# Attention and a top-1 expert layer on one core: logits by expert, choices turned and fetched through memory

### Which function is being tuned?

```python
xn = layernorm(x)                                    # x [4, 512, 128]
k, v = split((xn @ w_kv_down) @ w_kv_up); q = xn @ w_q
y = softmax(causal(q k^T / 8)) v;  attn = y @ w_out
logits = xn @ Wg.T;  top1 = argmax(logits)           # 8 experts
xhat = layernorm(xn)
for e in range(8):
    h = gelu((xhat * ln_scale[e] + ln_bias[e]) @ W1[e] + b1[e])
    ffn += (top1 == e) * (h @ W2[e] + b2[e])
out = x + attn + ffn
```

### Which lines change?

The logits are computed with experts on the partitions, one sequence a step in steps 6 to 9, in three passes of 512 columns; the biases of the hidden layer get step 10. VectorE copies the logits to a buffer; transfers write them to memory and read them back with tokens on the partitions. VectorE chooses at step 13. The choices are written to memory, read back as rows for the second layer's bias, and read again for each expert as rows broadcast to its 32 hidden units. The transposes of the choices and the matmul that expanded them are left out, and the multiplication reads the fetched rows. The second bias holds high and low halves on 16 partitions and takes one pass instead of two.

```diff
--- before
+++ after
...
@@ -80,13 +81,13 @@
         ones = sb("ones", [P, 1])
-        expand = sb("expand", [E, E * HID], F32R)
         order = sb("order", [P, E])
...
                           (("stats", [NT, 6]), ("mv", [NT, 2]), ("nrm", [4, NT])))
-        logit = sb("logit", [P, NT, E])
+        logit = sb("logit", [P, E, NT])
         wg_parts = sb("wg_parts", [P, 2, E], F32R)
-        pick = sb("pick", [P, NT, E])
+        pick = sb("pick", [P, E, NT])
         best = sb("best", [P, 2, NT])
...
@@ -106,7 +106,13 @@
         maskT = mask_t[:]
-        b2_parts = (xh[0:E, PAIRS * C:(PAIRS + 1) * C], xh[0:E, (PAIRS + 1) * C:(PAIRS + 2) * C])
+        b2_parts = (xh[0:2 * E, PAIRS * C:(PAIRS + 1) * C], xh[0:2 * E, (PAIRS + 1) * C:(PAIRS + 2) * C])
+        by_expert = xhat[0:E, :, :].rearrange("e t c -> e (t c)")
+        chosen = [PR[1][1][:, 0:G * T].rearrange("p (g t) -> p g t", g=G), PT[0][:, 0:G, :], PT[0][:, G:2 * G, :],
+                  PT[1][:, 0:G, :]]
+        logits_dram = nc.dram_tensor("logits_dram", [E, TOK], F32).ap()
+        picks_dram = nc.dram_tensor("picks_dram", [E, TOK], F32).ap()
...
@@ -185,7 +192,9 @@
-        FOLDING, LOGITS, ROOT_STEP = {3: 1, 4: 2, 5: 3}, range(6, 14), 19
+        FOLDING, LOGITS, ROOT_STEP = {3: 1, 4: 2, 5: 3}, range(6, 11), 19
+        CHOOSING, STATS = 13, 14
...
@@ -251,6 +260,17 @@
+                if r == 1:
+                    sp.wait_ge(v_logit, B)
+                    sp.dma_start(logits_dram, by_expert).then_inc(d_lt, 16)
+                    sp.wait_ge(d_lt, 16)
+                    sp.dma_start(logit[:], logits_dram.rearrange("e (p j) -> p e j", j=NT)).then_inc(d_logit, 16)
+                    sp.wait_ge(v_pick, 1)
+                    sp.dma_start(picks_dram.rearrange("e (p j) -> p e j", j=NT), pick[:]).then_inc(d_pick, 16)
+                    sp.wait_ge(d_pick, 16)
+                    for h in range(2):
+                        sp.dma_start(mask_t[h * E:(h + 1) * E, :].bitcast(F32), picks_dram).then_inc(d_mask, 16)
             for q in range(2):
@@ -260,6 +280,15 @@
                 sp.dma_start(x_again[b].rearrange("p (t c) -> p t c", c=C), x_v[:, b * TT:(b + 1) * TT, :]).then_inc(d_xa[b], 16)
+            for b in range(B):
+                if b == 0:
+                    sp.wait_ge(s_t, 5 * UNITS)
+                if b == 1:
+                    sp.wait_ge(s_y, UNITS)
+                for e in range(E):
+                    g, p = e // (E // G), e % (E // G) * HID
+                    sp.dma_start(chosen[b][p:p + HID, g, :],
+                                 picks_dram[e:e + 1, b * T:(b + 1) * T].to_broadcast([HID, T])).then_inc(d_chosen[b], 16)
             for n, (b, t0, t1, _) in enumerate(PARTS):
@@ -284,18 +313,14 @@
                                     fill=BIG, base=0, pattern=[[-1, P]], channel_multiplier=1).then_inc(g_const, 1)
-            wide = scratch[0:E, 0:E * HID]
-            ordered(nc.gpsimd.memset(wide, 0.0))
-            ordered(nc.gpsimd.affine_select(out=wide.rearrange("e (f h) -> e f h", f=E),
-                                            in_=wide.rearrange("e (f h) -> e f h", f=E),
-                                            compare_op=ALU.not_equal, fill=1.0, base=0,
-                                            pattern=[[-1, E], [0, HID]], channel_multiplier=1))
-            nc.gpsimd.tensor_copy(expand[:], wide).then_inc(g_const, 1)
+            ordered(nc.gpsimd.memset(below[:], -1.0))
+            nc.gpsimd.affine_select(out=below[:], in_=below[:], compare_op=ALU.is_ge, fill=0.0, base=-E,
+                                    pattern=[[0, 1]], channel_multiplier=1)
             nc.gpsimd.memset(ones[:], 1.0)
...
             last.then_inc(g_const, 1)
-            pool.wait_ge(g_const, 4)
+            pool.wait_ge(g_const, 3)
...
@@ -590,15 +615,15 @@
-                dve.wait_ge(v_logit, NT // 2)
-                ordered(nc.vector.tensor_reduce(best[:, 0, :], logit[:], mybir.AxisListType.X, ALU.max))
-                ordered(nc.vector.tensor_tensor(pick[:], logit[:], best[:, 0, :].unsqueeze(2).to_broadcast([P, NT, E]),
-                                                ALU.is_ge))
-                ordered(nc.vector.tensor_tensor(pick[:], pick[:], order[:].unsqueeze(1).to_broadcast([P, NT, E]),
+                dve.wait_ge(d_logit, 16)
+                tops = [best[:, m, :].unsqueeze(1).to_broadcast([P, E, NT]) for m in range(2)]
+                by_token = [part[:].rearrange("p e t -> p t e") for part in (logit, pick)]
+                ordered(nc.vector.tensor_reduce(best[:, 0, :], by_token[0], mybir.AxisListType.X, ALU.max))
+                ordered(nc.vector.tensor_tensor(pick[:], logit[:], tops[0], ALU.is_ge))
+                ordered(nc.vector.tensor_tensor(pick[:], pick[:], order[:].unsqueeze(2).to_broadcast([P, E, NT]),
                                                 ALU.mult))
-                ordered(nc.vector.tensor_reduce(best[:, 1, :], pick[:], mybir.AxisListType.X, ALU.max))
-                nc.vector.tensor_tensor(pick[:], pick[:], best[:, 1, :].unsqueeze(2).to_broadcast([P, NT, E]),
-                                        ALU.is_ge).then_inc(v_pick, 1)
+                ordered(nc.vector.tensor_reduce(best[:, 1, :], by_token[1], mybir.AxisListType.X, ALU.max))
+                nc.vector.tensor_tensor(pick[:], pick[:], tops[1], ALU.is_ge).then_inc(v_pick, 1)
@@ -670,13 +695,8 @@
                 dve.wait_ge(p_logit, n + 1)
-                if n == 0:
-                    nc.vector.tensor_copy(bias_h[:], bx[:, 2 * P:2 * P + G])
-                halves = bx[:, P:P + 4 * E].rearrange("p (t h e) -> p t h e", t=2, h=2)
-                low = best[:].rearrange("p a t -> p (a t)")[:, 0:2 * E].rearrange("p (t e) -> p t e", t=2)
-                ordered(nc.vector.tensor_copy(low, halves[:, :, 1, :]))
-                nc.vector.tensor_tensor(logit[:, 2 * n:2 * n + 2, :], halves[:, :, 0, :], low,
-                                        ALU.add).then_inc(v_logit, 1)
+                dst, src = (by_expert[:, n * T:(n + 1) * T], bx[0:E, :]) if n < B else (bias_h[:], bx[:, 0:G])
+                nc.vector.tensor_copy(dst, src).then_inc(v_logit, 1)
@@ -692,7 +712,9 @@
                     low_weights()
-                n = u - LOGITS[-1] - 1
+                if u == CHOOSING:
+                    choose()
+                n = u - STATS
                 if n == 0:
...
@@ -734,23 +754,21 @@
             nc.vector.tensor_tensor(w2_parts[1], w2_sb[:], w2_parts[0].bitcast(F32), ALU.subtract)
-            nc.vector.tensor_tensor(b2_parts[1], b2_sb[:], b2_parts[0].bitcast(F32), ALU.subtract).then_inc(v_w, 1)
+            nc.vector.scalar_tensor_tensor(out=b2_parts[1], in0=b2_parts[0].bitcast(F32), scalar=below[:, 0:1],
+                                           in1=b2_sb[:], op0=ALU.mult, op1=ALU.add).then_inc(v_w, 1)
             for n in range(2):
...
             step(UNITS, ROUND, ROUNDS - 1, scores=False, more=False)
-            for b in range(B):
-                dve.wait_ge(p_maskT, b + 1)
-                nc.vector.tensor_copy(maskT[:, b * T:(b + 1) * T], kbank[b % 2][0:E, :]).then_inc(v_maskT, 1)
             for n in range(2, 4):
...
                 b, g = n // G, n % G
-                dve.wait_ge(p_exp, n + 1)
+                dve.wait_ge(d_chosen[b], 16 * E)
                 dve.wait_ge(a_hid, n + 1)
                 c = gT[:, g, b * T:(b + 1) * T]
-                nc.vector.tensor_tensor(c, ebank[n % 2][:], c, ALU.mult).then_inc(v_gm, 1)
+                nc.vector.tensor_tensor(c, chosen[b][:, g, :], c, ALU.mult).then_inc(v_gm, 1)
                 split_low(n + 4)
@@ -793,19 +811,19 @@
-            def logits(tiles):
-                for n, t in enumerate(tiles):
-                    c, at = slice(t * P, (t + 1) * P), P + 2 * n * E
-                    mm(bx[:, at:at + 2 * E].rearrange("p (h e) -> p h e", h=2), xh[:, c], wg_parts[:], start=True, stop=False)
-                    last = mm(bx[:, at:at + E], xl[:, c], wg_parts[:, 0, :], start=False, stop=True)
+            def logits(b):
+                c = slice(b * T, (b + 1) * T)
+                for n, (m, xx) in enumerate(((0, xh), (1, xh), (0, xl))):
+                    last = mm(bx[0:E, :], wg_parts[:, m, :], xx[:, c], start=n == 0, stop=n == 2)
                 last.then_inc(p_logit, 1)
...
                 for g in range(G):
-                    c = dst[:, 2 * P + g:2 * P + g + 1]
+                    c = dst[:, g:g + 1]
                     mm(c, w1b.rearrange("p e h -> p (e h)")[:, g * P:(g + 1) * P], ones[:, 0:1], start=True, stop=False)
-                    mm(c, b1_rows[:], ident[0:G, g:g + 1], start=False, stop=True)
+                    last = mm(c, b1_rows[:], ident[0:G, g:g + 1], start=False, stop=True)
+                last.then_inc(p_logit, 1)
@@ -818,10 +836,10 @@
                     n = u - LOGITS[0]
-                    if n == 0:
-                        pe.wait_ge(v_cols, 1)
+                    if n < B:
+                        logits(n)
```

(44 more changed lines are left out.)

### What did one profiled run look like?

How to read it: one execution, slowest core, us unless ns; L and a number is a source line. 1 busy time by engine, 2 the same in 40 slices (tenths; PEclk the granted TensorE clock), 3 DMA queues, 4 the chain that set the end, 5 groups by cost and what they waited for, 6 DMA issues and landing times.

```text
span 378.3 us, 7578 instructions
## 1 busy us (share of the span) xinstructions
PE 361.4 (96%) x2580; PEld 268.7 (71%) x2580; DVE 313.6 (83%) x1054; ACT 265.6 (70%) x790; POOL 301.6 (80%) x300
## 2 busy tenths in 40 slices
PE   3679999999999999999999999999999999999996
PEld 2457777777777777777777777777777776645774
DVE  4866888888888888899999999999999888566983
ACT  2466788767777777777777777777777788726781
POOL 2399999887888888899999999999999899411441
PEclk9978999999999999999999999999999999999999
DMA  8200000001000000010000000300000001200001
GB/s 232 83 0 3 2 0 3 0 30 55 3 2 0 2 1 3 29 55 2 2 3 2 0 3 28 113 1 3 2 0 2 3 0 50 63 2 0 28 28 56
DMA packets 11497, 8.42 MB, mean 22 GB/s; under 512 B 1570, under 2 KB 10308, under 8 KB 11460
## 3 DMA queue, kind: packets, MB, share of 16 engines
q1 hardware_dynamic: 10884, 7.49, 6.3%
q10 hardware_dynamic: 576, 0.46, 0.4%
HBM read 4.54 MB, written 1.05 MB: 15 GB/s over the span
## 4 chain that ended last, share of the span: by engine, by line
PE 88%; DVE 5%; ACT 3%; DMA 1%; POOL 1%; issue 1%; ACTq 0%; DVEq 0%; POOLq 0%
PE by L877 19%; PE s L860 18%; PE pt L868 14%; PE bx L831 7%; PE bx L837 6%; PE by L846 6%; PE by L868 4%; PE pt L1032 2%; PE pt L1038 2%; PE pt L1033 2%; PE s L993 1%; DMA yT<-in_L_attn_w_kv_up_dram 1%; ACT PR L406 1%; PE bx L782 1%; DVE s L619 1%; POOL yT L303 1%
## 5 line engine op out<-in xcount | busy, mean ns | idle before, releaser
L314 POOL TENSOR_SCALAR PR<-PR,rden 128x512 f32<-128x512 f32 (+3 forms) x256 | 274.2, 1092 | 24.6 <-DVE rden L631 24.6
L406 ACT ACTIVATE PR<-s,mn 128x512 f32<-128x512 f32 (+3 forms) x256 | 132.1, 528 | 58.2 <-DVE mn L619 58.2
L619 DVE CUSTOM_DVE_ANT_0 s<-s,pos_qk 128x512 f32<-128x512 f32 (+3 forms) x256 | 117.5, 521 | 1.2 <-PE s L860 1.0
L877 PE MATMUL by<-PT,VS 128*64 128x256 f32 (+3 forms) x512 | 76.0, 439 | 0.3 <-issue 0.3
L868 PE MATMUL pt<-ident,PR 128*128 128x128 f32 x512 | 66.5, 273 | 0.3 <-DVE PT L637 0.3
L868 PEld LDWEIGHTS pt<-ident,PR 128*128 128x128 f32 x512 | 59.5, 140 | 9.6 <-issue 1.1
L877 PEld LDWEIGHTS by<-PT,VS 128*64 128x64 f32 x512 | 34.3, 136 | 37.3 <-issue 31.0
L406 ACT ACTIVATION_READ_ACCUMULATOR PR<-s,mn 128x1 f32 x256 | 52.3, 204 | 0.0
L860 PE MATMUL s<-KH,QH 64*128 64x512 f32 (+3 forms) x256 | 47.0, 364 | 2.8 <-ACT KH L391 2.8
L415 ACT ACTIVATE PT<-pt 128x512 f32<-128x512 f32 (+2 forms) x96 | 40.5, 457 | 9.6 <-PE pt L868 9.6
L637 DVE COPY PT<-pt 128x512 f32<-128x512 f32 (+2 forms) x96 | 45.6, 503 | 1.3 <-PE pt L868 1.3
(11 more groups left out here) (182 smaller groups left out, 548.9 us busy)
## 6 DMA issues: line engine op xcount, KB each, us to landing
w_qk<-w_later SPq DMA_DIRECT2D x6, 256.0 KB, 2.3
yT<-in_L_attn_x_dram SPq DMA_DIRECT2D x4, 256.0 KB, 4.5
PR<-in_L_attn_x_dram SPq DMA_DIRECT2D x4, 256.0 KB, 3.9
yT<-in_L_attn_w_kv_up_dram SPq DMA_DIRECT2D x2, 384.0 KB, 5.2
w_v<-w_later SPq DMA_DIRECT2D x3, 256.0 KB, 2.5
out_dram<-VS SPq DMA_DIRECT2D x3, 256.0 KB, 2.2
w_later<-in_L_attn_w_out_dram SPq DMA_DIRECT2D x1, 512.0 KB
yT<-in_L_attn_w_q_dram SPq DMA_DIRECT2D x1, 384.0 KB, 5.7
```

The costliest lines, as they stand in the source:

```text
L314: last = nc.gpsimd.tensor_scalar(rows, rows, rden[i][:, col:col + 1], None, ALU.mult)
L406: last = nc.scalar.activation(PR[i][h][:, ROWS[j]:ROWS[j] + w], src[:, c0:c0 + w], ACT.Exp, scale=-1.0, bias=mn[i][:, col:col + 1], accum_ ...
L619: last = nc.vector.tensor_tensor_reduce(out=src[:, c0:c0 + w], in0=src[:, c0:c0 + w], in1=pos_qk[:, 512 - w:512], scale=1.0, scalar=3.0e38 ...
L877: last = mm(by[h * DH:(h + 1) * DH, j * P:T], VS[s][:, j, i * P + h * DH:i * P + (h + 1) * DH], PT[h][:, j, j * P:T], start=j == 0, stop=j ...
```

### How long did it take before?

| | before |
|---|---|
| median of 3 runs | 380.3 us (380.13 to 380.92) |
| profiled execution's own time | 380.08 us |
| its span in the profile | 378.3 us |
| TensorE busy | 361.4 us (96%) |
| VectorE busy | 313.6 us (83%) |
| GpSimd busy | 301.6 us (80%) |
| ScalarE busy | 265.6 us (70%) |
| TensorE's share of the chain that ended last | 88% |
| mean granted TensorE clock | 0.991 of full |

### Faster or slower?

The edit saved 0.9% of the run time.

The changed kernel took 377.08 us, the median of 6 runs (376.33 to 377.21); the kernel before took 380.22 us (379.52 to 380.92, 6 runs). The ratio is 0.991, with a 95% interval of 0.9896 to 0.9923: a gain of about 0.9%, clear of the noise. The profiled execution took 377.1 us, its span is 375.4 us.

The account below looks back on a forecast made before the run. The prediction took TensorE, busy for 96% of the span, to bound the kernel. From 380.3 us it took 2.2 us for the logits and 2.5 us net for the tail: 375.6 us, between 371.5 and 379.2.

Parts of the forecast that it names:

- the tail's net: After the attention steps and around the last one: work leaving TensorE less waits for fetched rows, 2.5 us off.
- The logits, 2.2 us forecast: Early attention steps: eight steps' extra 4.9 us replaced by four steps of three passes, some 2.8 us; 2.2 us off.
- The tail, 7 us at most and 4 to 5 given back: Tail: turning (2.1 us), expansion (3.9 us), four bias passes (about 1 us) leave TensorE; waits for fetched rows return 4 to 5.
- The choice moved to step 13: Attention steps: transfers of logits and choices have several steps to land and should cost nothing.
- The rival, 0.9 us an issue: Tail fetch: broadcast issues cost 0.9 us, not 0.5; last rows some 9 us later, kernel about 382 us; slower 0.11.

### Why was the prediction right: the tail's net held, the logits were taken at twice their worth?

The forecast was 375.6 us, faster, between 371.5 and 379.2 us; measured were 377.08 us. The kernel became faster because TensorE, which bounds it, lost work on its path: the turning of the choices ahead of the last attention product (1.75 us; with the transposes put back alone, the stretch from the thirtieth to the last attention product grew from 16.41 to 18.17 us again, and the kernel took 378.36 us) and part of the work on logits (1.15 us between the first and the thirtieth attention product, called the loop below). What was to come after the last product, from the expansion by matmul and the bias passes, was nearly all given back: VectorE waited 4.8 us for rows that one queue fetched with 24 transfers at 0.46 us each, and with those 24 left out the kernel took 373.43 us, 3.65 us less.

- **The logits, 2.2 us forecast.** Mis-sized: the loop shortened by 1.15 us, and with the old logits put back it lengthened by 1.33 us (377.91 us against 377.08). The forecast put eight old steps with logits 0.61 us above a step without, 4.9 us, and four new ones at the length of their passes, 0.7 us each, 2.8 us; the difference of these is 2.1 us, and it took 2.2. The 0.61 us came from one short pair of steps, 9.08 us apart. Most steps without logits are 9.15 us apart, so the old logits cost 0.54 us a step, 4.3 us in all. The new ones cost 0.68 to 0.81 us a step, more than their passes, 3.1 us in all. The biases, which the forecast did not price, cost 1.13 us on top of the logits of an old step (10.82 us long) and cost 1.24 us in a step of their own (10.39 us). The net is 1.1 us.
- **The choice moved to step 13.** The forecast put this and the two round trips of logits and choices through memory at nothing, and they cost nothing: the choice lengthens its step as much there (9.75 us) as it had at step 28 (9.70 us), and no engine waited for the transfers of logits, or for the choices as the second layer's bias reads them.
- **The tail, 7 us at most and 4 to 5 given back.** The forecast took off the turning of the choices, their expansion and four bias passes, and gave most of it back to waits for the fetched rows, which leaves 2.5 us. That net is what was measured (1.75 us before the last attention product and 0.75 us behind it). Both of its parts were about 1 us too large and cancelled, which is luck: with only the first sequence's rows fetched the two stretches gained 1.74 and 4.24 us, 6.0 us in all, and the waits took back 3.5 us of that. The mechanism was the one named: a sequence's rows became free 3.7 us apart, the length of eight issues, and VectorE's multiplications and splits stand in order behind them, so TensorE idled for 3.58 us in the 19 us after the last product (before 0.19 us). With four transfers a sequence and the same bytes VectorE waited 1.8 us and the kernel took 375.02 us.
- **The rival, 0.9 us an issue.** The forecast's way to a slower kernel, 382 us, was that each issue of a broadcast costs 0.9 us. It did not come: issues took 0.46 us, a little under the 0.51 us of the reloads of x before. The kernel did end slower than before, at 382.91 us, in a form with two transfers a sequence, but for another reason: the transfer engines stayed a quarter busy and rows landed 5.4 us apart, where the same bytes in four transfers filled the engines to 0.9.
- **What no term held: the start.** In the seven profiles of this case the first attention product was copied between 40.55 and 41.89 us, with no order by kernel: at 40.55 us in the form with two transfers and at 41.31 us in the changed kernel, whose code up to there is the same. The two run alike up to 15.9 us, with TensorE's passes of 512 columns (pairs of them where they use half the rows) 0.42 to 0.59 us apart; from there on most come 0.23 to 0.34 us apart in the form with two transfers, in the changed kernel only from 19.6 us on. Both fall back once, shortly after TensorE had stood idle for 2.06 us: the granted clock is 0.51 between 25.6 and 28.9 us in the one and 0.53 between 26.4 and 29.9 us in the other, the lower of its two levels (1.2 and 2.4 GHz). The changed kernel's profile reached its first copy 0.75 us later than the profile of the kernel before; if its start is chance as those of the others are, so is this part of the difference of 2.9 us between the two spans. The medians of six runs are less subject to it.

### What carries over to other kernels?

Work taken off the binding engine pays in full only where what replaces it is ready in time: read from the timeline when the first consumer needs each part, and count transfers as well as bytes, since one queue issued them one after another at 0.46 us each, at 64 KB as at 128 KB. Merge them until issue no longer binds, but keep the outermost dimension wide: with the rows of a sequence fetched by four transfers with 32 copies outermost instead of eight the kernel took 375.02 us instead of 377.08, with two that had four rows outermost 382.91 us. To divide a gain of a few microseconds between stages, measure stretches between the same events in both traces: in the five profiles with the new logits the stretch from the first to the thirtieth attention product repeats to 0.1 us, while their starts lie up to 1.3 us apart.

### What did the runs show of the hardware?

- Two operands from SBUF beside GpSimd. VectorE's multiplication of the hidden layer took 0.68 to 0.69 us in all eight cases while it read the rows from a PSUM bank; none of these began while GpSimd was splitting. In the changed kernel it reads both operands from SBUF. Six of the eight took 0.68 to 0.69 us again, and the two that began during a split on GpSimd took longer, 1.17 us and 1.77 us:

```profile
335.47 1.27 POOL L368 TENSOR_TENSOR xl<-yT,xl 128x512 fp32r<-128x512 f32 x1 [7.41 <-ACT xl L459]
...
336.12 1.17 DVE L771 TENSOR_TENSOR w_later<-PT,w_later 128x512 f32<-128x512 f32 x1 [2.18 <-DMA PT<-picks_dram]
...
344.36 1.65 POOL L368 TENSOR_TENSOR KL<-yT,KH 128x512 fp32r<-128x512 f32 x1 [7.61 <-ACT KH L459]
...
344.78 1.77 DVE L771 TENSOR_TENSOR w_later<-PT,w_later 128x512 f32<-128x512 f32 x1
```

  That adds 1.6 us to VectorE's time in the tail; what it is worth in the kernel's time was not measured by itself. Both end 0.55 us after the split on GpSimd does, as if VectorE had been held until then; so do the other six such cases in the profiles of this document, which took 0.90 to 1.78 us. The Trainium skill says in "GPSIMD Engine Reference" (section "Specifications") that GpSimd shares its SBUF interfaces with VectorE and that VectorE's instructions with two SBUF inputs contend; the rows here agree. Whether an operand in PSUM spares the multiplication no run here shows.
- The spread of a transfer. A sequence's 512 KB of rows came free 5.4 us after those of the sequence before when two transfers with four rows outermost fetched them (the transfer engines 24% busy), and 3.7 us after when eight transfers with 32 copies outermost did, where issue bound it.
- The issue of a transfer. The queue issued 64 KB and 128 KB transfers every 0.46 us. Of six 256 KB ones in the form with two transfers a sequence it issued four every 0.55 us; the last two took it 1.91 and 3.30 us.
